# Splitting the first projection's key and value weights between the first query tiles

### Which function is being tuned?

```python
def _ln(x, g, b):
    m = jnp.mean(x, axis=-1, keepdims=True)
    v = jnp.var(x, axis=-1, keepdims=True)
    return (x - m) * jax.lax.rsqrt(v + EPS) * g + b

def _attn(xq, xc, Wq, Wk, Wv, Wo, bo):
    q = (xq @ Wq).reshape(B, N, HEADS, D_HEAD)
    k = (xc @ Wk).reshape(B, S, HEADS, D_HEAD)
    v = (xc @ Wv).reshape(B, S, HEADS, D_HEAD)
    scores = jnp.einsum('bnhd,bshd->bhns', q, k) * D_HEAD ** (-0.5)
    attn = jax.nn.softmax(scores, axis=-1)
    out = jnp.einsum('bhns,bshd->bnhd', attn, v).reshape(B, N, HEADS * D_HEAD)
    return out @ Wo + bo

x = _attn(_ln(x, g1, b1), _ln(x, g1, b1), Wq1, Wk1, Wv1, Wo1, bo1) + x
...
```

### What does the change do?

In `steps` the splits of the keys' and of the values' weights leave the place between `var` and `scale` of batch 0. The keys' two pieces now follow the third query tile of batch 0, the values' two pieces the seventh. The raw key weights are laid over the buffer `v_sb` of value rows, where they were laid over the rows of split queries and keys, and three waits of ScalarE are fitted to that: the first `shift` waits for the queries' weights alone, the first query tile waits for no weight, and the first value tile waits for the keys' weights.

```diff
--- before.py
+++ after.py
@@ -312,9 +312,9 @@
             pass
         z = [[sb(f"z{n}_{h}", [P, KT, NQ], F32R) for h in ("hi", "lo")] for n in range(NZ)]
         if not after:
+            sp_hi, sp_lo = split_rows()
             with nc.sbuf_tensor(f"{name}_k_raw", [P, 2, 1024], F32) as k_raw:
                 pass
-            sp_hi, sp_lo = split_rows()
         v_sb = sb("v_sb", [P, VPL, a.inner])
         if after:
             x_from = sb("x_from", [P, KT, NQ])
@@ -358,7 +358,7 @@
                             + kvs[30:37] + shift + kvs[37:])
             steps += of(LAST, qs)
         else:
-            steps = of(0, mean) + split(None, attn[3]) + of(0, var_) + split(attn[3], attn[5]) + of(0, scale + shift)
+            steps = of(0, mean) + split(None, attn[3]) + of(0, var_ + scale + shift)
             def with_lead(b, part):
                 out = []
                 for kind, m in part:
@@ -376,7 +376,8 @@
 
             for b in range(B):
                 now = qs + kvs
-                steps += with_lead(b, now[:3]) + of(b + 1, mean) + with_lead(b, now[3:7]) + of(b + 1, var_)
+                steps += with_lead(b, now[:3]) + (split(attn[3], attn[4]) if b == 0 else []) + of(b + 1, mean)
+                steps += with_lead(b, now[3:7]) + (split(attn[4], attn[5]) if b == 0 else []) + of(b + 1, var_)
                 steps += with_lead(b, now[7:14]) + of(b + 1, scale) + with_lead(b, now[14:18]) + of(b + 1, shift)
                 steps += with_lead(b, now[18:])
 
@@ -640,7 +641,7 @@
                 elif kind == "shift":
 
                     if b < NZ:
-                        act.wait_ge(w_split, len(pieces))
+                        act.wait_ge(w_split, split_by[attn[3]] if b == 0 and not after else len(pieces))
                     if b >= NZ:
                         act.wait_ge(d_tile, last_d("q" if cross else "qk", b - NZ))
                         if not cross:
@@ -660,7 +661,7 @@
                     nc.scalar.copy(c[0][:, m], ctx_raw[:, m]).then_inc(ctx_hi_done, 1)
                 elif kind in ("q", "k"):
                     n, w = split_no[step], NQ if kind == "q" else k_place(m)[2]
-                    if n == 0:
+                    if n == 0 and after:
                         act.wait_ge(w_split, split_by[attn[4]])
                     act.wait_ge(d_tile, d_no[step] + 1)
                     if n >= SPL:
@@ -669,7 +670,9 @@
                 elif kind == "v":
                     ch, hf = divmod(m, VH)
                     n, r = b * a.NC + ch, a.chunk_rows(ch)
-                    if n >= VPL and hf == 0:
+                    if n == 0 and hf == 0:
+                        act.wait_ge(w_split, split_by[attn[4]])
+                    elif n >= VPL and hf == 0:
                         act.wait_ge(v_stored[n % VPL], 16 * (n // VPL))
                     act.wait_ge(a_tile, a_no[step] + 1)
                     nc.scalar.copy(v_sb[0:r, n % VPL, hf * vw:(hf + 1) * vw], a_bank(step)[0:r]).then_inc(a_read, 1)
```

### What did one profiled run look like?

How to read it: one execution, slowest core, us unless ns; L and a number is a source line. 1 busy time by engine, 2 the same in 40 slices (tenths; PEclk the granted TensorE clock), 3 DMA queues, 4 the chain that set the end, 5 groups by cost and what they waited for, 6 DMA issues and landing times. The chain is left out here.

```text
span 3356.1 us, 48179 instructions
## 1 busy us (share of the span) xinstructions
PE 3164.3 (94%) x17084; PEld 1852.5 (55%) x17084; DVE 2265.4 (68%) x4098; ACT 1807.2 (54%) x3369; POOL 1090.7 (32%) x537
## 2 busy tenths in 40 slices
PE   7999997999789999999999999799898799999989
PEld 5744445788645555555555477533577544444357
DVE  5558774434467777777777455499665699999844
ACT  4445553444334444444444444367665288888854
POOL 1057770000157778777877700012100000000000
PEclk9999998999879999999999999889999699999999
DMA  6989968998976766677666513344716623333140
GB/s 232 342 232 245 241 177 316 342 340 310 290 167 147 166 151 147 150 159 161 149 148 151 186 67 128 125 134 136 265 70 224 220 73 94 104 98 100 57 148 26
DMA packets 367127, 588.80 MB, mean 175 GB/s; under 512 B 47152, under 2 KB 197216, under 8 KB 365736
## 3 DMA queue, kind: packets, MB, share of 16 engines
q1 hardware_dynamic: 361978, 582.45, 58.6%
q10 hardware_dynamic: 4910, 3.27, 0.4%
HBM read 344.19 MB, written 241.29 MB: 174 GB/s over the span
## 5 line engine op out<-in xcount | busy, mean ns | idle before, releaser
L2420 ACT ACTIVATE a_prob<-a_ring 128x512 f32<-128x512 f32 (+1 forms) x1088 | 552.2, 617 | 407.3 <-PE a_ring L2335 398.6
L2165 DVE TENSOR_REDUCE a_blk_max<-a_ring 128x1 f32<-128x402 f32 x1024 | 517.7, 569 | 282.2 <-PE a_ring L2156 281.5
L1882 ACT ACTIVATE a_prob<-a_ring 128x512 f32<-128x512 f32 (+1 forms) x1088 | 582.3, 605 | 135.9 <-PE a_ring L1804 130.5
L2280 POOL TENSOR_TENSOR a_prob_sum<-a_prob,a_prob_sum 128x1024 f32<-128x1024 f32 x256 | 604.1, 2402 | 2.2 <-ACT a_prob L2420 2.2
L1927 DVE TENSOR_REDUCE a_blk_max<-a_ring 128x1 f32<-128x402 f32 x1024 | 506.6, 567 | 33.8 <-PE a_ring L1791 27.1
L2351 PE MATMUL a_pv<-a_prob,a_v 128*64 128x512 f32 (+1 forms) x2176 | 508.1, 606 | 0.0
L2334 PE MATMUL a_ring<-a_q_stack,a_k_stack 128*128 128x512 f32 (+1 forms) x1088 | 455.3, 418 | 8.3 <-DMA a_q_second<-maxima 6.1
L2335 PE MATMUL a_ring<-a_q_second,a_k_second 65*128 65x512 f32 (+1 forms) x1088 | 437.0, 402 | 0.0
L2280 POOL TENSOR_TENSOR a_prob_sum<-a_prob 128x1024 f32<-128x1024 f32 x128 | 302.5, 2373 | 334.9 <-DVE a_chunk_sum L2480 200.1
L1822 PE MATMUL a_pv<-a_prob,a_v 128*32 128x256 f32 (+2 forms) x4096 | 340.4, 406 | 13.7 <-ACT a_prob L1882 7.8
L1791 PE MATMUL a_ring<-a_k_stack,a_q_stack 63*128 63x402 f32 (+1 forms) x1280 | 281.6, 423 | 38.7 <-DMA a_q_stack<-q_lo_self 18.1
(11 more groups left out here) (273 smaller groups left out, 4821.4 us busy)
## 6 DMA issues: line engine op xcount, KB each, us to landing
a_k_stack<-k_hi_cross SPq DMA_DIRECT2D x96, 400.5 KB, 4.5
a_v<-v_cross SPq DMA_DIRECT2D x48, 768.0 KB
a_k_stack<-k_lo_cross SPq DMA_DIRECT2D x80, 400.5 KB, 6.0
a_k_second<-k_hi_cross SPq DMA_DIRECT2D x32, 801.0 KB, 12.6
v_cross<-p_v_sb SPq DMA_DIRECT2D x48, 512.0 KB
k_hi_cross<-p_split_hi SPq DMA_DIRECT2D x120, 200.0 KB, 3.4
k_lo_cross<-p_split_lo SPq DMA_DIRECT2D x120, 200.0 KB, 4.2
a_q_stack<-q_hi_self SPq DMA_DIRECT2D x64, 256.0 KB, 4.3
```

The costliest lines, as they stand in the source:

```text
L1882: nc.scalar.activation(prob[0:keys, tau % RC, m, :], ring[0:keys, score_place(e) % BANKS, :], ACT.Exp, scale=a.scale).then_inc(exp_done, 1)
L2165: return nc.vector.reduce_max(dst, bank[:, 0:a.blk], AX.X)
L2280: nc.gpsimd.tensor_tensor(prob_sum[:, h], prob_of(i * NCP + cp, h), other, ALU.add)\
L2420: nc.scalar.activation(prob_of(w, h)[0:keys, ch % 2, :], ring[0:keys, score_bank(e), :], ACT.Exp, scale=a.scale).then_inc(exp_done, 1)
```

### How long did it take before?

| | before |
|---|---|
| median of 3 runs | 3351.63 us (3350.3 to 3367.52) |
| the profiled execution's own time | 3357.87 us |
| its span in the trace | 3356.1 us |
| TensorE busy | 3164.3 us (94%) |
| VectorE busy | 2265.4 us (68%) |
| ScalarE busy | 1807.2 us (54%) |
| TensorE clock granted, mean | 0.959 |

### Faster or slower?

Run time stayed within half a per cent, down by 0.24%.

| | before | after |
|---|---|---|
| median (22 runs of each) | 3353.13 us (3342.49 to 3372.36) | 3347.97 us (3338.32 to 3354.91) |
| the profiled execution's own time | 3357.87 us | 3354.13 us |
| its span in the trace | 3356.1 us | 3352.3 us |
| TensorE busy | 3164.3 us | 3160.0 us |
| TensorE clock granted, mean | 0.959 | 0.963 |

The ratio of after to before is 0.9976, with a 95% interval of 0.9965 to 0.9987; that ratio stands for 8.0 us. The medians lie 5.2 us apart and the two profiled spans 3.8 us.

The account below looks back on a forecast made before the run. The prediction took a chain across VectorE and ScalarE to bound the start, and TensorE from then on. 4.4 us saved less 0.4 us of stalls is 4.0 us, so 3351.6 - 4.0 = 3347.6 us, range 3340 to 3356 us.

Parts of the forecast that it names:

- The bound and the 4.4 us: At the start, a VectorE and ScalarE chain, not TensorE, bounds; without two splits the first query tile comes 4.4 us sooner.
- The return of the splits: Between the first query tiles, TensorE bounds; VectorE and ScalarE have room for 4.6 us more, with stalls of 0.4 us.
- The clock: In TensorE's first stretch, the clock was 0.80, the lower level for its first part; the same loss expected, only sooner.
- The sum: At the start, 4.4 us saved less 0.4 us of stalls gives 4.0 us.
- All later work shifts with it: Behind the start, all later work shifts by the 4.0 us saved: 3351.6 - 4.0 = 3347.6 us.

### Why was the prediction right, and where a step was off?

It was said that the kernel would take 3347.6 us, in a range of 3340 to 3356 us, with no move over 0.5%. It took 3347.97 us against 3353.13 us before. That the two times lie 0.4 us apart is in part luck. The forecast started from 3351.6 us, a median of three runs, where 22 runs gave 1.5 us more, and its gain of 4.0 us was 1.2 us less than that of the medians. The range also holds the time before, so the time alone doesn't show that the change did anything; the first product's start, forecast at 23.9 us, is the sharper test.

**The main cause** is that TensorE's first product of the first projection starts 4.38 us sooner, at 23.91 us in place of 28.29 us, and that all later work starts from there. VectorE, the last link of the chain in front of it, no longer makes the low parts of the key and value weights (2.29 and 2.35 us) between its reciprocals and its scaling of x. ScalarE's rounded copies of the same weights moved with them, but they hadn't held the chain up: in the kernel before they ended at 18.06 us, and the reciprocals at 20.15 us. When those splits were instead made four times in front, the first product came 15.4 us later and the kernel took 15.5 us longer. When only the new layout and the new waits were kept and the splits put back, the kernel took 3354.17 us against 3354.12 us, no change.

**The bound and the 4.4 us.** It was said that a chain over VectorE and ScalarE bounds the start, that the square roots would hold the scaling up for almost nothing, and that the first product would come at 23.9 us. The scaling started at 20.26 us and the product at 23.91 us. Right, in this execution. The chain also has a link on TensorE that was not named: the reciprocals wait for the variance product of batch 0. It took 3.58 us in the trace before and 3.78 us in the trace after, but 3.00 us in the kernel with the new layout alone and 1.98 us in the one with only the values' split moved. In the kernel with the new layout alone the first product came 0.67 us before that of the kernel before, with all the splits in front.

**The return of the splits.** It was said that TensorE bounds the stretch behind, that VectorE and ScalarE had room for 4.6 us more by their busy time, and that the keys' split would still stall TensorE through the ring of four banks, 0.4 us in all. The stall was 0.31 us at batch 1's variance, and with the values' split alone moved it was not there. The account of the stall and its size were right. But the argument from busy time was wrong as it stood: with VectorE's share of the splits made twice, TensorE waited 2.17 us for a bank, and 0.79 us for the values' weights, and the whole gain was gone (3356.1 us, where the kernel before took 3354.12 us in the same rounds). VectorE was busy for only 4.37 of 12 us there before, yet the chain from the keys' split over the centring to the bank that it frees had next to no slack left: in the kernel after, the centring ended at 35.86 us, and the seventh query tile, which uses the bank that held batch 1's mean, started at 36.25 us.

**The clock.** It was said that the lower clock would cost the same, only sooner. It cost 0.22 us more in the profiled pair, which is within the scatter of this cost. The first matmuls started 0.43 us apart both before and after, and later ones 0.23 us. From the first product to batch 1's mean, 18 matmuls, it took 6.28 us before and 6.50 us after, where 18 at 0.23 us take 4.1 us. Idling for 7.69 us in place of 12.26 us thus saved none of it. In the four other profiled kernels the same stretch took 6.60 to 6.94 us, so a difference of a few tenths of a us in one trace is no effect of the change. By the Trainium skill, "TensorE: Matmul & The Clock Gate", section "Wait — 56ns, not 53.3ns?", matmuls of 512 columns start 426.7 ns apart while the array is cold and 215.7 ns once it is warm. This case agrees with the first (0.43 us); its warm beat was 0.23 us.

**The sum.** 4.4 less 0.4 was said to be 4.0 us; at the first value product it was 3.8 us (4.38 less 0.22 in the first three query tiles, 0.31 of stall and 0.08 in batch 1's variance product itself). The term for the stall was near; the 0.22 and 0.08 us had no term.

**All later work shifts with it.** That is right at the end and on average, but not at each place. In the one profiled pair the lead was 3.7 us at the first attention's first product with the values, 5.5 us at the second projection's first key product, and 10.2 us at the last scores of the second attention (1892.3 against 1902.5 us). There TensorE then waited 5.62 us for the output weights' split, which took 16.05 us on VectorE in place of 6.69 us, and the matmuls behind the wait started 0.43 us apart for about 5 us, which took another 2.3 us of the lead. It was 2.2 us at the first mean behind it (1921.8 against 1924.0 us) and 3.8 us at the end. The split in the kernel before, then the split and the wait in the kernel after:

```profile
1898.79 6.69 DVE L1134 TENSOR_TENSOR p_L_xattn_Wo_lo<-p_w_raw,p_L_xattn_Wo_hi 128x1024 fp32r<-128x1024 f32 x2 [0.24 <-ACT p_L_xattn_Wo_hi L1125]
```

```profile
1888.56 16.05 DVE L1137 TENSOR_TENSOR p_L_xattn_Wo_lo<-p_w_raw,p_L_xattn_Wo_hi 128x1024 fp32r<-128x1024 f32 x2 [0.24 <-ACT p_L_xattn_Wo_hi L1128]
...
1904.66 0.79 PE L1312 MATMUL p_ps<-p_o_hi,p_L_xattn_Wo_hi 128*128 128x512 f32 x1 [5.62 <-DVE p_L_xattn_Wo_lo L1137]
```

In no other of the six profiled kernels did that split take over 7 us. GpSimd added up probabilities through most of the first of its two pieces, which took 14.9 us by itself; whether that held VectorE up, and whether the change makes it likelier, isn't shown. Over single executions the time varies by more than the gain: the kernel after ran from 3338.32 to 3354.91 us.

**What stays open.** The interval of the ratio, 0.9965 to 0.9987, stands for 4.4 to 11.7 us, and the 3.8 us that the traces account for lie just outside it, while the medians give 5.2 us. The kernel before itself moved between the two sets of runs: the 22 beside the changed kernel had a mean of 3355.2 us, 7.3 us above the changed kernel's 3347.9 us, and the 31 beside the four other kernels 3353.3 us, only 5.4 us above it. The kernel with only the values' split moved also measured more (4.7 us) than its 2.1 us of earlier start, though within its interval, and the layout alone measured 0.1 us between medians, with a lower end of the interval at 0.998. Whether an earlier start is worth a little more than itself or the rounds fell so can't be told from these runs.

### What carries over to other kernels?

In front of the first matmul only what it reads belongs on the engine that ends the chain; what a later tile reads can be prepared between tiles, and the gain is at most about the duration of what was moved, less the stalls that it makes in its new place. The place to put it is chosen by the chain that it enters, not by the engine's busy share. Here the keys' split stood in front of the read of batch 1's mean, whose bank TensorE needed again 5.8 us after that product's start (30.41 and 36.25 us); it had next to no slack. The values' split stood in front of the read of batch 1's variance, whose bank was needed again after 8.6 us (37.93 and 46.57 us), as value tiles with their own banks lie between; it was free at its own length, and cost 0.79 us when it was made twice. To verify a gain of some microseconds in a kernel whose runs scatter by more, make the suspected cost several times as long and see whether the time follows.

### What did the runs show of the hardware that was not expected?

- The first matmuls after the idle stretch at the start ran at half the later rate in every kernel, whether TensorE had idled for 7.69, 12.26 or 27.38 us: from the first product to batch 1's mean it took 6.50, 6.28 and 6.60 us. The length of this stretch doesn't follow the idle time: in the changed kernel with the splits between made twice, after 7.69 us of idling too, it took 6.90 us; with the values' split alone moved, after 11.15 us, 6.85 us; and with the new layout alone, after 12.41 us, 6.94 us. So a lead at the first product of up to 0.7 us can be gone one statistic later, as it was with the new layout alone (27.62 against 28.29 us, then 34.56 against 34.57 us).
- The granted clock in the records didn't always show it. In the kernel before, the stretch view gave 0.50 where the matmuls started 0.43 us apart:

```profile
28.00:32.00 4.00, 3.71 (x9) 2.97 (x10) 0.17 (x2) 0.59 (x1) 0.00 (x0) 0.50 0.00 0
```

  In the kernel after it gave 1.00 over the same slow matmuls:

```profile
24.00:28.00 4.00, 4.00 (x10) 3.13 (x11) 0.46 (x1) 0.59 (x1) 0.00 (x0) 1.00 0.00 0
```

  The same was seen with the splits made four times in front, from 44 to 48 us. So the change in the mean granted clock (0.959 to 0.963) is no evidence that TensorE ran faster; the distance between starts is what to read. That agrees with the Trainium skill, "TensorE: Matmul & The Clock Gate", section "Seeing it yourself", which warns that the recorded events of the clock gate have been seen to be unreliable and are to be cross-checked.
- A stall of only 2.17 us in the middle of full work was followed by the lower of the two clock levels, 1.2 GHz, for about 3 us: batch 1's variance took 3.20 us in place of 1.96 us. In this one run a short wait of TensorE cost more than its length, by 1.2 us in that product alone. The stretch view of that kernel, with the clock in the third column from the end:

```profile
40.00:43.00 3.00, 3.00 (x6) 1.46 (x5) 2.82 (x5) 2.80 (x5) 0.00 (x0) 0.50 0.85 322
```
